# VectorE takes part of the exponentials in the second attention, and the query blocks there are taken in another order

## The edit

The exponentials in b go to base 2 as in a, so that the bias band and the scale are multiplied by LOG2E. VectorE makes 14 banks in each of b's 4 groups (those well away from the diagonal). The blocks of b are taken in the order 7, 6, 0, 5, 1, 4, 2, 3. The ring of b has 9 buffers instead of 6, which gives 234 trips in a group instead of 228; the narrow ones come at the end of a group. Both attentions have two buffer sets for VectorE's exponentials instead of three. The output bias is added to X by VectorE, once for each block in the second group, and no longer by GpSimd ahead of them. The scratch memory for GpSimd's DMA descriptors is set to 8192 bytes.

```diff
@@ -15,8 +15,9 @@
 DEPTH = len(TRIPS)
 PROBS = 2 * DEPTH
 BLOCKS = 4
+STEP_ORDER = (7, 6, 0, 5, 1, 4, 2, 3)
 ASIDE_FROM, ASIDE_EVERY, ASIDE_LAG = 6, 6, 10
-JOBS = 3
+JOBS = 2
 LOG2E = 1.4426950408889634
 POWER = (1.00000007165, 0.693146967065, 0.240221197239, 0.0555071327373, 0.00967554133385, 0.00132764719165)
 LOWEST_POWER = -115.0
@@ -306,7 +307,7 @@
 
         @block.scalar
         def _(act):
-            scale = HD ** -0.5 * (LOG2E if rope else 1.0)
+            scale = HD ** -0.5 * LOG2E
 
             def root(c):
                 act.wait_ge(var_ready, VT * (c + 1))
...
@@ -509,12 +510,12 @@
                     if c == 0:
 
                         for h in range(HEADS):
-                            last = nc.vector.tensor_scalar(band[:, h, :], band[:, h, :], far[:, h:h + 1], None, ALU.subtract)
+                            last = nc.vector.tensor_scalar(band[:, h, :], band[:, h, :], far[:, h:h + 1], LOG2E, ALU.subtract, ALU.mult)
                         link(last)
                     if c == 1:
                         link(nc.vector.tensor_reduce(bias_top[:, :], band[:, :, :].rearrange("p h n -> p (h n)"), AX, ALU.max,
                                                      apply_absolute_value=True))
-                        nc.vector.tensor_scalar(lane_flag[:, :], bias_top[:, :], SAFE_BIAS, None, ALU.is_gt).then_inc(band_ready, 1)
+                        nc.vector.tensor_scalar(lane_flag[:, :], bias_top[:, :], SAFE_BIAS * LOG2E, None, ALU.is_gt).then_inc(band_ready, 1)
             dve.wait_ge(norm_max, steps)
             link(nc.vector.tensor_reduce(most[:, :], top[:, :, :].rearrange("h c s -> h s c"), AX, ALU.max))
 
...
@@ -698,7 +699,7 @@
     KT, QC, R = N // P, N // QW, QW // P
     banks, tiles = [], []
     for s in range(QC):
-        q = QC - 1 - s if causal else s
+        q = blocks[s]
         if causal:
 
             keys = [R * q] + list(range(R * q - 2, -1, -1)) + ([R * q - 1] if q else [])
@@ -717,27 +718,31 @@
     rounds = ring // DEPTH
     cycles = rounds * -(-len(banks) // (rounds * sum(TRIPS)))
     narrow = cycles * sum(TRIPS) - len(banks)
-    short = {(i + 1) * cycles // narrow - 1 for i in range(narrow)}
+    short = set(range(cycles - narrow, cycles)) if causal else {(i + 1) * cycles // narrow - 1 for i in range(narrow)}
     widths = [w for cycle in range(cycles) for w in (TRIPS[:-1] + (TRIPS[-1] - 1,) if cycle in short else TRIPS)]
     trips = [(sum(widths[:t]), w) for t, w in enumerate(widths)]
     assert sum(widths) == len(banks) and len(trips) % ring == 0
-    if causal:
-        return banks, trips, tiles, {}
     trip_of = [t for t, (_, n) in enumerate(trips) for _ in range(n)]
-    aside, tiles = {}, []
+    aside, by_key, tiles = {}, tiles, []
     for s in range(QC):
-        mine = [b for b, x in enumerate(banks) if x[0] == s]
-        begin, end = trip_of[mine[0]], trip_of[mine[-1]]
+        whole = [b for b, x in enumerate(banks) if x[0] == s and x[1][0][3] == QW]
+        begin = trip_of[whole[0]]
+        mine = [b for b in whole if not causal or banks[b][1][0][0] < R * blocks[s] - 1]
+        if not mine:
+            tiles += [x for x in by_key if x[0] == s]
+            continue
+        end = trip_of[mine[-1]]
         t = begin + ASIDE_FROM
-        while t + ASIDE_LAG - 1 <= end:
+        while t + ASIDE_LAG + (1 if causal else -1) <= end:
             if trips[t][1] == TRIPS[-1]:
                 aside[trips[t][0] + TRIPS[-1] - 1] = (t, min(t + ASIDE_LAG, end))
                 t += ASIDE_EVERY
             else:
                 t += 1
-        streams = [sorted((aside[b][1] if b in aside else trip_of[b], b, p) for b in mine for p in banks[b][1] if p[1] == h)
+        streams = [sorted((aside[b][1] if b in aside else trip_of[b], b, p) for b in whole for p in banks[b][1] if p[1] == h)
                    for h in range(GROUP)]
         tiles += [(s, None, [x[1:] for x in together]) for together in zip(*streams)]
+        tiles += [x for x in by_key if x[0] == s and x[2][0][1][3] < QW]
     return banks, trips, tiles, aside
 
 
@@ -750,19 +755,22 @@
     N = shift_dram.shape[2]
     KT, QC, R = N // P, N // QW, QW // P
     VW = GROUP * 2 * HD
-    ring = PROBS if causal else PROBS + DEPTH
-    banks, trips, tiles, aside = attention_plan(N, causal, ring)
+    ring = PROBS + DEPTH
+    banks, trips, tiles, aside = attention_plan(N, causal, ring, L["blocks"])
     asides = sorted(aside)
     ASIDES = len(asides)
     aside_in = {aside[b][0]: j for j, b in enumerate(asides)}
     BANKS, T, TILES = len(banks), len(trips), len(tiles)
     steps = range(QC)
-    block_of = lambda s: QC - 1 - s if causal else s
+    block_of = lambda s: L["blocks"][s]
     banks_before = [sum(x[0] < s for x in banks) for s in range(QC + 1)]
     tiles_before = [sum(x[0] < s for x in tiles) for s in range(QC + 1)]
     trip_of = [t for t, (_, n) in enumerate(trips) for _ in range(n)]
     tile_trip = [max(aside[b][1] if b in aside else trip_of[b] for b, _ in x[2]) for x in tiles]
     assert tile_trip == sorted(tile_trip)
+    if not causal:
+        for i in range(1, TILES):
+            tile_trip[i] = min(max(tile_trip[i], tile_trip[i - 1] + 1), T - 1)
     ends = [[i for i in range(TILES) if tile_trip[i] == t] for t in range(T)]
 
     used_by = [max(i + 1 for i, x in enumerate(tiles) if any(trip_of[b] <= t and b not in aside for b, _ in x[2])) for t in range(T)]
@@ -865,8 +873,7 @@
                     for made in (2 * i, 2 * i + 1):
                         sp.wait_ge(L["stored"][made], 16 * 8)
                     load_chunk(sp, L, qk_dram, v_dram, 0, c)
-                    if i == 1:
-                        load_block(2)
+            load_block(2)
             load_block(3)
             sp.dma_start(wu[:, :, :], w["out"]).then_inc(weights, 16)
             sp.dma_start(bias[:, 0, :], w["b_out"]).then_inc(weights, 16)
@@ -956,7 +963,7 @@
                     elif follows:
                         act.wait_ge(tile_done, g * TILES + (used_by[t - ring] - TILES))
                     nc.scalar.activation(probs[t % ring][:, 0:n * QW], scores[t % DEPTH][:, 0:n * QW], ACT.Exp,
-                                         scale=1.0 if causal else 1 / LOG2E).then_inc(exp_done, 1)
+                                         scale=1 / LOG2E).then_inc(exp_done, 1)
 
             for g in range(GROUPS):
                 group(g, g > 0)
@@ -966,13 +973,6 @@
             for i, c in enumerate(load_order[1:]):
                 nc.gpsimd.memset(k_split[c][HALF + SHIFT_ROW:HALF + LAST_TERM, :, :].bitcast(F32), 1.0).then_inc(ones_ready, 1)
                 pool.wait_ge(ones_ready, i + 1)
-            pool.wait_ge(weights, 48)
-            for c in range(QC):
-                if c >= 1:
-                    pool.wait_ge(based, c)
-                nc.gpsimd.tensor_tensor(X[:, c * R:(c + 1) * R, :], X[:, c * R:(c + 1) * R, :], bias[:, :, :].to_broadcast([P, R, 256]),
-                                        ALU.add).then_inc(based, 1)
-            pool.wait_ge(based, QC)
 
         @block.vector
         def _(dve):
@@ -1005,6 +1005,11 @@
             def divide(g, s, done):
                 dve.wait_ge(inverted, g * QC + done)
                 nc.vector.tensor_tensor(out_sb[:, s % 2, :], out_sb[:, s % 2, :], inverse[:, s % 2, :], ALU.mult).then_inc(divided, 1)
+                if g == 1:
+                    c = done - 1
+                    dve.wait_ge(weights, 48)
+                    nc.vector.tensor_tensor(X[:, c * R:(c + 1) * R, :], X[:, c * R:(c + 1) * R, :],
+                                            bias[:, :, :].to_broadcast([P, R, 256]), ALU.add).then_inc(based, 1)
 
             refined_by, refinings = {}, [0]
 
...
@@ -1104,7 +1110,7 @@
 
 
 
-    X, num, wu, wg, out_sb, inverse, at = (L[x] for x in ("X", "num", "wu", "wg", "out_sb", "inverse", "order"))
+    X, num, wu, wg, out_sb, inverse, at = (L[x] for x in ("X", "num", "wu", "wg", "out_sb", "inverse", "blocks"))
     N = num.shape[2]
     E = wg.shape[2]
     steps, VT = N // QW, QW // P
@@ -1704,7 +1710,8 @@
                 hold = lambda name, shape, dt=F32: held.enter_context(nc.sbuf_tensor(f"{layer}_{name}", shape, dt))
                 band = None if rope else hold("band", [P, HEADS, 2 * P])
                 blocks, chunks = N // QW, TI // KEYS
-                L = {"order": list(range(blocks))[::1 if rope else -1], "load_order": list(range(chunks))[::1 if rope else -1],
+                L = {"order": list(range(blocks))[::1 if rope else -1], "blocks": list(range(blocks)) if rope else STEP_ORDER,
+                     "load_order": list(range(chunks))[::1 if rope else -1],
                      "X": hold("X", [P, TI, C]), "k_split": {},
                      "q_split": hold("q_split", [HALF + ROWS, BLOCKS, PAIRS, QW], F32R), "values": hold("values", [P, TI, GROUP * 2 * HD]),
                      "num": hold("num", [P, 2, N])}
@@ -1777,7 +1784,8 @@
     import concourse.bacc as bacc
```

(10 more changed lines are left out.)

## What the kernel has to compute

```python
def _L0_attn_b_ref(x, Wqkv, bqkv, Wout, bout, rel_emb):      # 16 heads of 16
    ...
    attn = jnp.einsum('bhtd,bhsd->bhts', q, k) / scale
    bias = _rel_bias(rel_emb, T)       # distance clipped to 128; -inf above the diagonal
    attn = attn + bias[None, :, :, :]
    attn = jax.nn.softmax(attn, axis=-1)
    out = jnp.einsum('bhts,bhsd->bhtd', attn, v)
    ...
x = x + _L0_attn_a_ref(_layernorm(x, axis=-1), ...)
x = x + _L0_ffn_ref(_layernorm(x, axis=-1), ...)
x = x + _L0_attn_b_ref(_layernorm(x, axis=-1), ...)
x = x + _L0_ffn_ref(_layernorm(x, axis=-1), ...)
```

## Baseline

| what | us |
|---|---|
| median of 3 runs | 3905.73 (3904.13 to 3908.03) |
| the profiled execution | 3903.95 |
| its span | 3902.2 |
| TensorE busy | 3479.9 (89%) |
| ScalarE busy | 2973.3 (76%) |
| VectorE busy | 2189.5 (56%) |
| GpSimd busy | 247.5 (6%) |
| exponentials of b, from the first start to the last start | 2499.7 to 3523.2 |

### Profiler output for the unedited kernel

One profiled execution on the slowest core, in us unless ns is written; L12 is line 12 of the kernel. 1 busy time (PEld: TensorE's weight loads), 2 busy tenths in 40 slices (PEclk: granted clock), 3 DMA queues, 4 the chain that ended last, 5 costly groups with the idle time before them and its releaser, 6 DMA issues. The chain is left out here.

```text
span 3902.2 us, 57439 instructions
## 1 busy us (share of the span) xinstructions
PE 3479.9 (89%) x22104; PEld 1277.1 (33%) x22104; DVE 2189.5 (56%) x4288; ACT 2973.3 (76%) x3008; POOL 247.5 (6%) x193
## 2 busy tenths in 40 slices
PE   7599999999999999999992997799998999996297
PEld 4222223222222322322241553323222322234154
DVE  8777767766776776777666325324325124246642
ACT  4599999999999999999950114599898998992011
POOL 0200000000000000000000341200000000000143
PEclk9799999999999999999995998899999999998599
DMA  7700003000120003000021336711213022002143
GB/s 229 205 11 7 12 12 61 12 12 12 34 39 12 11 8 66 12 7 9 4 86 42 87 87 220 199 24 31 50 26 69 7 45 50 12 15 92 42 108 67
DMA packets 138763, 207.96 MB, mean 53 GB/s; under 512 B 19184, under 2 KB 85360, under 8 KB 136304
## 3 DMA queue, kind: packets, MB, share of 16 engines
q1 hardware_dynamic: 126192, 187.40, 17.6%
q0 software_dynamic: 12288, 16.79, 2.5%
HBM read 118.91 MB, written 76.55 MB: 50 GB/s over the span
## 5 line engine op out<-in xcount | busy, mean ns | idle before, releaser
L958 ACT ACTIVATE a_probs<-a_scores 128x1024 f32<-128x1024 f32 (+1 forms) x1764 | 1785.1, 1167 | 53.0 <-PE a_scores L930 51.5
L903 PE MATMUL a_sums<-a_probs,a_values 128*32 128x512 f32 x7760 | 1095.9, 607 | 8.8 <-DVE a_out_sb L996 5.5
L958 ACT ACTIVATE b_probs<-b_scores 128x1024 f32<-128x1024 f32 x912 | 968.8, 1286 | 55.7 <-DVE b_scores L1066 35.5
L930 PE MATMUL a_scores<-a_q_split,a_k_split 50*128 50x512 f32 x4096 | 848.7, 457 | 37.1 <-DMA a_q_split<-shift 25.3
L930 PEld LDWEIGHTS a_scores<-a_q_split,a_k_split 50*128 50x128 f32 x4096 | 381.9, 185 | 962.6 <-ACT a_probs L958 786.5
L903 PE MATMUL b_sums<-b_probs,b_values 128*32 128x512 f32 (+3 forms) x4608 | 573.7, 575 | 16.7 <-DVE b_out_sb L996 15.5
L930 PE MATMUL b_scores<-b_q_split,b_k_split 50*128 50x512 f32 (+3 forms) x2304 | 460.4, 441 | 73.3 <-ACT b_probs L958 53.8
L1066 DVE TENSOR_TENSOR b_scores<-b_scores,b_band 128x256 f32<-128x256 f32 (+2 forms) x560 | 182.6, 398 | 611.3 <-PE b_scores L930 611.1
L1044 DVE SCALAR_TENSOR_TENSOR a_powers<-a_powers,a_logs 128x512 f32<-128x512 f32 x648 | 450.6, 695 | 4.1
L930 PEld LDWEIGHTS b_scores<-b_q_split,b_k_split 50*128 50x128 f32 x2304 | 211.8, 187 | 550.5 <-ACT b_probs L958 469.2
L1026 DVE TENSOR_SCALAR a_logs<-a_scores 128x512 f32<-128x512 f32 x216 | 148.3, 687 | 247.8 <-PE a_scores L930 247.8
(11 more groups left out here) (336 smaller groups left out, 2507.0 us busy)
## 6 DMA issues: line engine op xcount, KB each, us to landing
qk_parts<-a_num SPq DMA_DIRECT2D x64, 256.0 KB, 4.0
qk_parts<-b_num SPq DMA_DIRECT2D x64, 256.0 KB, 3.4
a_k_split<-qk_parts SPq DMA_DIRECT2D x96, 128.0 KB, 4.4
a_w<-in_w SPq DMA_DIRECT2D x24, 512.0 KB, 5.3
b_k_split<-qk_parts SPq DMA_DIRECT2D x96, 128.0 KB, 4.4
b_w<-in_w SPq DMA_DIRECT2D x24, 512.0 KB, 5.0
values<-a_v SPq DMA_DIRECT2D x8, 1024.0 KB, 5.7
a_values<-values SPq DMA_DIRECT2D x16, 512.0 KB, 5.8
```

The source lines that it names most:

```text
L903: last = nc.tensor.matmul(sums[h * 2 * HD:(h + 1) * 2 * HD, lo:lo + w], values[:, k, h * 2 * HD:(h + 1) * 2 * HD], source[:, at:at + w], s ...
L930: last = nc.tensor.matmul(scores[t % DEPTH][:, at:at + w], k_split[k // KEYS][head_rows(h, ROWS), h // 2, k % KEYS * P:(k % KEYS + 1) * P] ...
L958: nc.scalar.activation(probs[t % ring][:, 0:n * QW], scores[t % DEPTH][:, 0:n * QW], ACT.Exp, scale=1.0 if causal else 1 / LOG2E).then_inc ...
```

## Expected

The prediction took ScalarE's exponentials to set the pace in the second attention, with TensorE close behind. Its terms, -15 - 14 + 9 = -20 us, gave 3884 us, range 3860 to 3899.

## Measured

The edit saved 0.77% of the run time.

| | median, us (runs) | ratio to the kernel before, 95% interval |
|---|---|---|
| before, beside it | 3906.88 (4 runs, 3904.13 to 3909.95) | |
| changed | 3875.40 (4 runs, 3872.60 to 3884.14) | 0.9923 [0.9905, 0.9942] |

What follows compares the result with a forecast made beforehand.

Steps and rivals of the forecast that it cites:

- -15 us by VectorE's 56 banks: Second attention: moving 56 banks off ScalarE removes 24 us of its work, but gives only about 15 us, as TensorE keeps its work.
- 0.468 us a bank: Second attention: the time a bank takes in a large block, about 0.468 us, before VectorE takes any banks.
- 0.449 that I set against it: First attention, where VectorE already makes some exponentials: (1785.1 + 53.0)/4096 = 0.449 us a bank, the comparison for the second attention.
- -14 us by the order of the blocks: Second attention: of 36 us of ScalarE time lost at four group ends (about 9 us each), reordering the blocks wins 14.
- sized its wait at about 5 us: Second attention: copying block 0's sums waits perhaps 5 us for block 7's store, queued behind loads, with VectorE and TensorE held.
- +9 us for narrower trips and VectorE's load: Narrower trips at each group's end, VectorE's queue with 56 jobs of nine operations, and sixteen bias additions together cost 9 us.
- Two buffer sets leave the first attention as it was: First attention: fewer buffer sets cost nothing, as a job's buffers are free before the job after next needs them.

## Looking back

### Why the prediction was right in the time, and wrong in where it came from

I predicted 3884 us, a gain of 20; measured were 3875.4 and 31.5. The total lay within the range by luck, as steps missed in both directions. The main cause of the gain is the output bias additions, moved from GpSimd to VectorE: alone they brought 21.1 us, and the smaller scratch memory alone 7.1. What is left of the 31.5 us for all that was done to the second attention is some 3 us.

- **The main cause was a step I had with the wrong sign.** I counted the sixteen bias additions on VectorE within a loss of 9 us, and their removal from GpSimd as nothing. But in the kernel before, GpSimd's additions of 2.38 to 2.71 us stretched VectorE's operations of 0.42 to 0.69 us to 2.6 to 2.9 us, and TensorE once stood 11.30 us waiting for exponentials that VectorE makes. The first attention's exponentials went from 1835.3 to 1821.1 us. With the additions moved alone and nothing else changed, the kernel took 3889.0 us in place of 3910.1, a ratio of 0.9944 [0.9928, 0.9961], and these exponentials 1816.5 us.
- **"-15 us by VectorE's 56 banks": right mechanism, too large.** That TensorE keeps its work and takes most of the saving back was right; ScalarE's work fell by 19.4 us, where I had 24. With the banks given back to ScalarE, the second attention's exponentials took 1032.9 us instead of 1025.5, so that the banks gave 7.4 us; in the old order of blocks it was 0.6 us by the profiles and 7 by the medians. Both are near the 6 us by which the same code differs between executions. The term that was mis-sized is the 0.468 us a bank. It is the mean of a whole large block, with its banks near the diagonal, of which VectorE makes none. Away from the diagonal (from one score matmul to the next) a bank took 0.452 us in block 7 and 0.458 in block 6 with no bank on VectorE, already near the 0.449 that I set against it, and 0.441 and 0.456 with them.
- **"-14 us by the order of the blocks": wrong sign.** With the blocks in the old order, 7 down to 0, and all else as changed the kernel took 3859.6 us, 16 us less than the change. I had the reason in hand, the store of block 7's sums queued behind loads, and sized its wait at about 5 us; the trace has 3.8 to 4.1 us in three groups. What I left out is what such a wait costs besides: TensorE and ScalarE stop, and the clock, which falls to 0.50 here also without this wait, stayed there for 17.1 us instead of 6.8 in two of the three groups (the same eight matmuls take 1.94 us in place of 1.07). With the store issued ahead of the loads the kernel took 3859.8 us in place of 3875.4, and the second attention's exponentials 1009.3 in place of 1025.5: the three waits, 11.9 us of VectorE's time, cost 16 us. Then the new order does as well as the old one, and no better.
- **"+9 us for narrower trips and VectorE's load": wrong sign.** The bias additions, part of it, are told above. With the old order and no banks for VectorE, so that in the second attention only the ring of nine and the narrow trips at a group's end were left, its exponentials took 1012.2 us; three traces with the old code have 1023.5, 1029.3 and 1029.4. The kernel before had waits of the same kind, 11.3 us for stores, and these were gone. Which of the two does it is open.
- **Missed: 12.5 us behind the second attention.** Before, the last blocks were the two smallest. The copy of the last sums waited 3.80 us for a store, and two blocks instead of one were left to be inverted there, each with a reciprocal of 3.35 us ahead of the next block's work; that this is the reason is read from the traces and has no run of its own. The stretch took 78.9 us before, 66.4 after, and 76.1 with the old order put back, so 9.7 us of it are the order's.
- **Missed: 7.3 us behind the two expert stages,** by the smaller scratch memory. Set alone, it gave a ratio of 0.9984 [0.9975, 0.9994], with 6.8 and 7.9 us in those stretches in place of 10.0 and 11.3. Why it does is open.
- **"Two buffer sets leave the first attention as it was": nothing speaks against it.** Five kernels with two sets and the additions on VectorE took 1817.3 to 1822.9 us there, and the one with three sets 1816.5. No run changed the sets alone.

So in the second attention's exponentials the parts all but cancelled: a gain of 11 to 17 us from the ring and the narrow trips, 1 to 7 from VectorE's exponentials, and 14 or more lost again to the order. The sum is 1025.5 us against 1023.5 to 1029.4 with the old code.

### What to carry to other kernels

When an engine that seems idle shares time with a saturated one, compare the length of the same instruction inside and outside their overlap: here 0.69 us that became 2.9 us told what no count of busy time did. Before a second engine takes work from the engine that sets the pace, look at how busy the one right behind it is in the very stretch where work is taken; with TensorE at 34.12 of 35 us there was little to win. And when blocks are reordered, walk through the in-order queue of the DMA issuer for each short block: a store that frees a buffer belongs ahead of loads that are wanted much later. Last, trace the same code more than once before a difference of some us in one stage is given to a change.

### What the hardware showed that was not expected

- VectorE's operations with one tensor input and 0.42 us were held about as long as those of 0.69 us: 2.56 to 2.60 and 2.82 to 2.90 us, each about one GpSimd addition (2.38 to 2.71 us).
- Smaller scratch memory for GpSimd's DMA descriptors shortened the close of a stage with scatters by about 3.3 us (10.0 to 6.8, and 11.3 to 7.9), twice in the kernel.
- A wait of about 4 us cost about 5.4 us (16.2 us of b's exponentials for three). Around one of them the granted clock was 0.50 for 17.1 us, and for 6.8 us with the wait gone.
- The same code of b took 1023.5, 1029.3 and 1029.4 us in three executions, with the clock granted at 0.50 for 40.0, 52.7 and 52.8 us of it.
